# 32-expert step: the routing weights multiplied into the silu first, the up result second

**Trace summary.** The page is one execution under the profiler, slowest core; times in us unless marked ns, Lnnn a source line. Parts: engine busy times, 40 slices in busy tenths (PEclk is TensorE's granted clock), DMA queues, the critical chain, the costliest instruction groups (busy, mean ns, idle before and its releaser), DMA issues. The chain is left out here.

```text
span 3090.2 us, 47344 instructions
## 1 busy us (share of the span) xinstructions
PE 2771.6 (90%) x14144; PEld 1966.4 (64%) x14144; DVE 2015.3 (65%) x3579; ACT 1358.8 (44%) x3256; POOL 1388.6 (45%) x1434
## 2 busy tenths in 40 slices
PE   5997499999999999499958999988999996899998
PEld 2664267677677776266537888875455544788887
DVE  5322689989899999522264666565888875466655
ACT  2221355556566565222132222225988893222222
POOL 1332277677577767233231212104888883121210
PEclk8998699999999999599979999998999997999999
DMA  6112200000000000511132222210000001232222
GB/s 230 42 45 62 48 14 1 15 14 11 5 14 14 7 9 1 199 39 42 32 94 74 82 85 71 76 51 1 1 1 0 0 0 39 75 85 83 70 76 62
DMA packets 143857, 144.48 MB, mean 47 GB/s; under 512 B 64765, under 2 KB 106270, under 8 KB 143590
## 3 DMA queue, kind: packets, MB, share of 16 engines
q1 hardware_dynamic: 131942, 119.17, 13.1%
q0 software_dynamic: 7488, 18.63, 1.9%
q10 hardware_dynamic: 4224, 4.19, 0.4%
HBM read 126.72 MB, written 17.05 MB: 47 GB/s over the span
## 5 line engine op out<-in xcount | busy, mean ns | idle before, releaser
L1492 POOL TENSOR_TENSOR atm_probs_lo<-atm_probs,atm_probs_hi 128x512 fp32r<-128x512 f32 x256 | 329.4, 1311 | 72.6 <-ACT atm_probs_hi L1612 72.5
L600 ACT ACTIVATE f_e_h_hi<-f_e_h 128x512 fp32r<-128x512 f32 x192 | 121.4, 632 | 508.5 <-DVE f_e_h L692 508.5
L555 POOL TENSOR_TENSOR f_e_g_hi<-f_e_raw_g,zero 128x768 fp32r<-128x768 f32 x16 | 23.5, 1467 | 600.3 <-PE f4x_O L76 257.9
L2122 POOL TENSOR_TENSOR ssmm_mix<-ssmm_decay,ssmm_cb 128x512 f32<-128x512 f32 x128 | 189.2, 1478 | 191.1 <-DVE ssmm_decay L2383 177.8
L699 DVE TENSOR_TENSOR f_e_h_lo<-f_e_h,f_e_h_hi 128x512 fp32r<-128x512 f32 x192 | 151.4, 788 | 161.9 <-ACT f_e_h_hi L600 158.4
L2360 DVE SCALAR_TENSOR_TENSOR ssmm_conv<-ssmm_padded,ssm_conv_w_x,ssmm_conv 128x512 f32<-128x512 f32 x198 | 213.1, 1076 | 48.9 <-ACT ssmm_conv L2292 46.6
L1659 DVE TENSOR_REDUCE atm_row_max<-atm_S 128x1 f32<-128x512 f32 x256 | 168.3, 677 | 16.1 <-PE atm_S L1533 15.8
L1611 ACT ACTIVATE atm_probs<-atm_T 128x512 f32<-128x512 f32 x256 | 154.3, 603 | 41.5 <-PE atm_T L1552 40.4
L692 DVE TENSOR_TENSOR f_e_h<-f_lanes,f_e_silu 128x512 f32<-128x512 f32 x192 | 155.8, 812 | 9.5
L1612 ACT ACTIVATE atm_probs_hi<-atm_T 128x512 fp32r<-128x512 f32 x256 | 155.6, 608 | 0.0
L2383 DVE TENSOR_TENSOR_SCAN ssmm_decay<-ssmm_ps_decay,head_delta 128x512 f32<-128x512 f32 x128 | 154.9, 1210 | 0.0
(11 more groups left out here) (661 smaller groups left out, 8785.4 us busy)
## 6 DMA issues: line engine op xcount, KB each, us to landing
f_lanes<-f_weight_rows SPq DMA_DIRECT2D x128, 192.0 KB, 2.8
f_lanes<-f_weight_rows SPq DMA_DIRECT2D x128, 128.0 KB, 2.9
f_w_g<-in_L_ffn_w_dram SPq DMA_DIRECT2D x16, 512.0 KB, 8.6
f_w_u<-in_L_ffn_w_dram SPq DMA_DIRECT2D x16, 512.0 KB, 9.2
f_w_d<-in_L_ffn_w_dram SPq DMA_DIRECT2D x16, 512.0 KB, 10.0
f_lanes<-f_weight_rows SPq DMA_DIRECT2D x128, 64.0 KB, 2.0
f_e_raw_g<-in_L_ffn_wg_dram SPq DMA_DIRECT2D x32, 192.0 KB, 3.2
f_e_raw_u<-in_L_ffn_wu_dram SPq DMA_DIRECT2D x32, 192.0 KB, 3.7
```

The lines of the kernel that those rows point to most:

```text
L1492: nc.gpsimd.tensor_tensor(pr[j][1][:, :], pT[j][:, :], pr[j][0][:, :], ALU.subtract)\
L2122: nc.gpsimd.tensor_tensor(mt[j][:, :, :], lt[j][:, :, :], cb[j][:, :].unsqueeze(1).to_broadcast([P, HG, P]), ALU.mult)\
```

**Old kernel.**

| | before |
|---|---|
| median of 3 runs | 3093.23 us |
| profiled execution | 3091.86 us, span 3090.2 us |
| TensorE busy | 2771.6 us (90%) |
| VectorE busy | 2015.3 us (65%) |
| ScalarE busy | 1358.8 us (44%) |
| GpSimd busy | 1388.6 us (45%) |
| TensorE busy in 1652 to 2072 us (f4x) | 406.7 of 420 us, granted clock 0.98 |
| TensorE busy in 2657 to 3075 us (f6x) | 405.6 of 418 us, granted clock 0.98 |

**Reference program.**

```python
scores = jax.nn.sigmoid(x @ gate_w)
topk_w, topk_i = jax.lax.top_k(scores, TOP_K)
topk_w = topk_w / (jnp.sum(topk_w, axis=-1, keepdims=True) + 1e-20)
combine = jnp.sum(jax.nn.one_hot(topk_i, N_EXP, dtype=topk_w.dtype) * topk_w[..., None], axis=1)
g = jnp.einsum('td,edf->tef', x, wg)
u = jnp.einsum('td,edf->tef', x, wu)
act = jax.nn.silu(g) * u
routed = jnp.einsum('tef,efd,te->td', act, wd, combine)
```

**Modification.** In the steps with routing weights VectorE waits for the silu and the weight tile, multiplies them, then waits for the up product and multiplies it in. Steps without routing weights (the shared expert) keep their one multiplication; their wait for the up product comes after the other two.

```diff
                 k, j = sizes[c], n % 2
-                dve.wait_ge(self.s_u, i * N + (n + 1))
                 dve.wait_ge(self.s_silu, i * N + (n + 3))
                 dve.wait_ge(self.s_hhi, i * N + (n + 1))
                 if lanes:
-                    nc.vector.tensor_tensor(sg[j][0:k, :], psU[j][0:k, :], sg[j][0:k, :], ALU.mult)\
+                    dve.wait_ge(lanes.s_tile[n % lanes.RING], lanes.full(self, i, n))
+                    nc.vector.tensor_tensor(sg[j][0:k, :], lanes.tiles[n % lanes.RING][0:k, :], sg[j][0:k, :], ALU.mult)\
                         .then_inc(self.s_mul, 1)
                     dve.wait_ge(self.s_mul, i * N + (n + 1))
-                    dve.wait_ge(lanes.s_tile[n % lanes.RING], lanes.full(self, i, n))
-                    nc.vector.tensor_tensor(hf[j][0:k, :], lanes.tiles[n % lanes.RING][0:k, :], sg[j][0:k, :], ALU.mult)\
-                        .then_inc(self.s_h, 1)
-                else:
-                    nc.vector.tensor_tensor(hf[j][0:k, :], psU[j][0:k, :], sg[j][0:k, :], ALU.mult)\
-                        .then_inc(self.s_h, 1)
+                dve.wait_ge(self.s_u, i * N + (n + 1))
+                nc.vector.tensor_tensor(hf[j][0:k, :], psU[j][0:k, :], sg[j][0:k, :], ALU.mult)\
+                    .then_inc(self.s_h, 1)
                 dve.wait_ge(self.s_hhi, i * N + (n + 3))
```

**Predicted.** TensorE was taken to bound both passes. Splits give 10 us, first steps and pass ends 3, the clock 1 to 2, less 3 for short stalls and read-outs: 12 us, so 3081 us, range 3070 to 3090.

**Effect.**

| | before | after |
|---|---|---|
| median of 20 runs each | 3094.59 us (3088.0 to 3102.91) | 3085.68 us (3077.52 to 3096.76) |
| profiled execution, span | 3090.2 us | 3084.7 us |
| TensorE busy | 2771.6 us | 2769.2 us |
| VectorE busy | 2015.3 us | 2023.1 us |

What follows compares the result with a forecast made beforehand.

Steps and rivals of the forecast that it cites:

- main term: In the weight splits of both passes: 14 splits times 0.7 us, 10 us of the 12 us forecast.
- a quiet step wins nothing: Step without a weight split: low part there at 1853.52, down product starts at 1854.53, so 1.0 us of slack.
- each of 14 weight splits gives about 0.7 us: Where GpSimd splits the next group's weights, the chain behind the up product is about 0.7 us shorter; 10 us.
- a step behind a read-out of the down product: There VectorE is busy; together with splits that stall less than 0.7 us, this takes 3 us off the gain.
- short stalls: Some splits stall less than 0.7 us; deducted together with the steps behind a read-out, 3 us.
- the first step of each pass hides its slowed multiplication: At the start of each pass, about 1 us more each; 3 us together with the earlier pass ends.
- each pass ends 0.7 us earlier: At the end of both passes, 0.7 us each; 3 us together with the first steps' extra gain.
- 1 to 2 us come back from the clock: Matmuls that stay at the faster rate may return 1 to 2 us.

**Why the prediction was right on the time, and wrong on its main term.**

Forecast were 3081 us, 3070 to 3090, and a faster kernel; measured are 3085.68 us and a gain of about 9 us, ratio 0.9969 (0.996 to 0.9979). Below, the old order multiplies the up result in first and the routing weights second; the new order, the change, does it the other way round. The main cause of the outcome is where each of the two passes begins. In the old order the routing multiplication stood behind the first up product, where GpSimd's splitting of the weights held it for 2.31 us (1.65 in f6x). In the new order it is done before that product is ready, and the first down product starts 8.73 instead of 10.50 us after the first gate matmul, in both passes. With the new order in the first step of each round alone the kernel was already 0.19% faster (ratio 0.9981, 0.9965 to 0.9997); with it in every step but the first and the last of each round the ratio was 1.0001 (0.9987 to 1.0014).

- That TensorE bounds the passes and a quiet step wins nothing, since it has 1.0 us of slack: right. Quiet steps still take 4.18 us each.
- That each of 14 weight splits gives about 0.7 us, 10 us in all: this step failed for the 12 splits in the loop, 8.4 us of the 10. The shorter chain behind the up product was there (h and its low part start 0.70 us sooner), but the low part is held until a GpSimd operation ends, and that end did not move. The four steps around a split in mid round took 18.20 us before and 18.19 after, and 16.74 and 16.72 with the splitting left out in either order. The prediction took GpSimd's effect as a longer duration that an earlier start carries forward; it is a wait for an event, and an earlier start only lengthens the wait.
- That a step behind a read-out of the down product (VectorE's addition of the output to x) finds VectorE busy: right. At each of the three round boundaries of a pass both multiplications stand behind the read-out, and TensorE idles 2.70 to 2.78 us in either order. With the splitting in the loop left out it still idles 1.61 to 1.70 us in the old order and 1.51 to 1.59 in the new one. The forecast deducted 3 us for this and for short stalls together; 8.4 us had to be deducted.
- That the first step of each pass hides its slowed multiplication, about 1 us more than the 0.7, so 1.7 us a pass: right in kind. The beginnings gave 3.1 us (f4x) and 1.5 us (f6x), 4.5 instead of 3.4 us. The first down product started 1.77 us sooner in both, but how much that is was set by GpSimd: the low part in front of it ended 0.55 us behind the fifth of GpSimd's six operations instead of the sixth. In all twelve traced passes with GpSimd beside the first steps it ended 10.35 to 10.37 us after the first gate matmul where the first step had the old order and 8.58 to 8.60 us where it had the new one, although it started at 6.5 to 7.1 us in the latter. In f4x the clock gave the rest: behind the 2.9 us wait of the old order the first twelve down matmuls took 2.74 us, behind the 0.5 us wait of the new one 1.69 us. With GpSimd moved away from the first steps (the second group's weights split ahead of the pass) the order was worth 0.8 to 0.9 us there, counted from the first up product.
- That each pass ends 0.7 us earlier: right. From the last up matmul to the end of the pass it is 4.76 us before and 4.10 us after.
- That 1 to 2 us come back from the clock: about 1.3 us came, at the beginning of f4x and not at the splits in mid round. There the granted clock is 1.00 in both orders, and only the first of the twelve down matmuls takes 0.39 instead of 0.28 us. The six round boundaries together also take 0.9 us less, but that is chance (see below).

The page's sum of TensorE's idle time hid where it lies. Of the 14.4 us that the low part releases in f4x before, 8.3 stand at the three round boundaries, 3.0 at the first step, 1.6 at the last and 1.5 at the three splits in mid round. Only the first and the last step had anything to give to this change.

In the two traces the 7.2 us are 4.5 at the beginnings, 1.3 at the ends, 0.9 at the boundaries and 0.5 elsewhere in the passes. Beginnings and ends give 5.8 us; the medians differ by 8.9 us, and the ratio's interval is 6.5 to 12.4 us when put in microseconds. What the 3 us between 5.8 and 8.9 are, the clock's chance or something else, the runs leave open. That the total came close is in part luck: the beginnings gave more than forecast while the splits in the loop gave nothing, and these 3 us have no place in the account.

The Trainium skill, page "SBUF — State Buffer", says in section "Who interferes with whom" that a VectorE instruction with two inputs in SBUF contends with a GpSimd instruction that reads SBUF. In section "SBUF: two separate sides" it says that whichever of the two starts first has the shared ports for its whole instruction, while the other is blocked. The traces agree. Every low part or routing multiplication of over 1.3 us in either order (46 before, 39 after) ended 0.54 to 0.56 us after the end of a GpSimd operation. The multiplication of the up result, which has one input in PSUM, took 0.67 to 0.69 us in all 384 cases of the two kernels.

**What to carry to other kernels.**

When an operation is slow because another engine holds it, look for what it ends behind. If its end follows the end of one of the other engine's operations by a constant time, starting it somewhat sooner wins nothing, as at the splits in mid round. Starting it so much sooner that it gets in behind an earlier operation wins the whole distance between the two, as at the first step. Taking it off the chain or moving the other engine's work helps too.

Price such a change at the places where the chain is exposed, here the first and last step of a pass, apart from the loop: split the page's idle time by place before counting on it. Look also in the engine's queue for what stands ahead of the moved operation. A wait that the trace puts down to the last operation of a chain can have two causes at once, the chain and the other engine; shortening one leaves the other.

**What the runs showed of the hardware.**

A wait of TensorE at a round boundary is nearly the same each time, 2.70 to 2.78 us, but what follows is not: the granted clock falls from its higher to its lower level (2.4 to 1.2 GHz) for a while that differs. Six kernels keep the splits in the loop, with 36 such boundaries in their traces. The three steps across one take 16.8 to 17.2 us in 29 of them, 18.3 to 18.4 in six, and in one, where the clock did not fall at all, 16.1, for the same instructions but for VectorE's order. With the splitting left out TensorE idles 1.5 to 1.7 us at a boundary; there the clock stayed at 1.00 in all twelve, and the three steps take 14.3 to 14.5 us. The windows view over the second boundary of f4x, before and after:

```profile
1862.89:1881.23 18.34, 15.56 (x73) 13.31 (x72) 10.00 (x11) 3.57 (x6) 11.45 (x6) 0.81 0.14 40
```

```profile
1863.63:1880.77 17.14, 14.36 (x73) 12.41 (x72) 11.34 (x12) 3.57 (x6) 11.53 (x6) 0.90 0.14 46
```

The mean granted clock (column before the DMA share) is 0.81 in the one and 0.90 in the other, with the same 73 matmuls and 2.78 us of idle time in front of the down product in both. In f6x it was the other way round at the first boundary, 16.87 us before and 18.35 after. The six boundaries of an execution took 102.4 to 104.6 us together in the six traces, whichever the order.

The hold works in both directions. A GpSimd operation of a weight split took either 1.47 or 1.92 us (high part), 1.84 or 2.29 us (low part), within a few hundredths. In all 96 cases of the two kernels in which a held VectorE operation ended about 0.6 us after it had started, it took the longer time.

The parts of the kernel that the edits did not touch spread even more. The span less the two passes is 2233 us before and 2235 after, and between 2230 and 2241 us over the six traces whose edits lie inside the passes. A change of 9 us is smaller than that, so its place was read from the two passes and not from the whole span.
